# Layer 0 messages of a graph network: one-hots compared with keys that a DMA repeats on all partitions, and four pair buffers in PSUM

### What does this kernel compute?

```python
edge_index = jnp.stack([src, dst])
row, col = (edge_index[0], edge_index[1])
r_vec = edge_attr_tensor[:, :3]
dist = edge_attr_tensor[:, 3:4]
xj0, xj1 = _split(node_features[col])
m0, m1 = _tp(xj0, xj1, dist, r_vec[:, None, :], wm000, wm011, wm101, wm110)
d0, d1 = _lin(xj0, xj1, lm0, lm1)
msgs = _merge(m0 + d0, m1 + d1)
agg = jax.ops.segment_sum(msgs, row, num_segments=N)
...
x = _layernorm(x + layer0(x, edge_index, edge_attr_4, ...))
x = _layernorm(x + layer1(...))
x = _layernorm(x + layer2(...))
x = _layernorm(x + layer3(...))
```

### What does the change do?

The node numbers (`dst`) are also written to DRAM as a plain row, `dst_row`, in the order of the edge records, with -1 behind its end. In each step SyncE now issues, beside the four loads of records, four DMAs that repeat 128 keys of that row on all 128 partitions (four buffers). VectorE compares them with `own`, the node number that each partition stands for in each group, made once ahead of the loop. The spreading products on TensorE are gone, with their PSUM buffers, and the space holds two more pair buffers of gathered rows, four in all, so a pair waits for the pair four before it. The one-hots have four buffers instead of two.

```diff
@@ -103,6 +103,7 @@
         uv_i = net.sb("uv_i", [P, 2, P], I32, c)
         uv_f = net.sb("uv_f", [P, 2, P], F32, c)
         pad_i = net.sb("pad_i", [P, ER], I32, c)
+        no_key = net.sb("no_key", [P, ER], I32, c)
         pad = {w: net.sb(f"pad{w}", [P, n, w], F32, c) for _, w, n in net.pads}
         uv_split = net.sem("uv_split", c)
         ramps_made = net.sem("ramps_made", c)
@@ -117,6 +118,7 @@
         def _(pool):
             pool.iota(ramp_i[:, :], pattern=[[1, P]], base=0, channel_multiplier=0)
             pool.iota(pad_i[:, :], pattern=[[1, ER]], base=E, channel_multiplier=ER)
+            pool.iota(no_key[:, :], pattern=[[0, ER]], base=-1, channel_multiplier=0)
             pool.iota(part_i[:, :], pattern=[[0, 1]], base=0, channel_multiplier=1).then_inc(ramps_made, 1)
 
         @block.vector
@@ -156,7 +158,9 @@
             for rec, w, n in net.pads:
                 sp.dma_start(rec[E:E + n * P, :].rearrange("(p j) w -> p j w", j=n),
                              pad[w][:, :, :]).then_inc(pads_stored, 16)
-            sp.wait_ge(pads_stored, 16 * len(net.pads))
+            sp.wait_ge(ramps_made, 1)
+            sp.dma_start(net.dst_row[E:TOTAL, :].rearrange("(p j) o -> p (j o)", j=ER), no_key[:, :]).then_inc(pads_stored, 16)
+            sp.wait_ge(pads_stored, 16 * len(net.pads) + 16)
 
 
 def prepare_edges(net, ins, rec_dst, scheds, layers, fills, first, tab):
@@ -225,6 +229,7 @@
             moved_summed = net.sem("moved_summed", c)
             first_loaded = net.sem("first_loaded", c)
             first_scaled = net.sem("first_scaled", c)
+            row_stored = net.sem("row_stored", c)
             weights_loaded = net.sem("weights_loaded", c)
             scaled = net.sem("weights_scaled", c)
             x_turned = net.sem("tab_x_turned", c)
@@ -263,6 +268,8 @@
                     sp.dma_start(key_i[t][:, :], ins[t].rearrange("(p c) -> p c", p=EP)).then_inc(keys_loaded[t], 16)
                 for dst, src in first["plain"]:
                     sp.dma_start(dst, src).then_inc(first_loaded, 16)
+                sp.dma_start(net.dst_row[0:E, :].rearrange("(p c) o -> p (c o)", p=E // 400),
+                             ins["dst"].rearrange("(p c) -> p c", p=E // 400)).then_inc(row_stored, 16)
                 sp.dma_start(a4[:, :, :], ins["edge_attr_4"].rearrange("(p c) k -> p c k", p=EP)).then_inc(a4_loaded, 16)
                 load_piece(0)
                 load_piece(1)
@@ -292,6 +299,7 @@
                 for s in range(2):
                     sp.wait_ge(piece_stored[s], 16 * NQ // 2)
                 sp.wait_ge(weights_loaded, 16 * n)
+                sp.wait_ge(row_stored, 16)
 
             n_weights = sum(UP * (w.shape[0] // UP) for lay in layers for _, w in lay["chunks"].values()) \
                 + sum(len(lay["plain"]) for lay in layers)
@@ -476,6 +484,7 @@
 
             raw_rec = net.sb("raw_rec", [EP, 2, GC, RW], F32, c)
             raw_pos = net.sb("raw_pos", [EP, 2, GC], I32, c)
+            raw_key = net.sb("raw_key", [EP, 2, GC], I32, c)
             raw_copied = net.sem("raw_copied", c)
             raw_loaded = [net.sem(f"raw_loaded{s}", c) for s in range(2)]
             pos_ready = net.sem("pos_ready", c)
@@ -493,7 +502,9 @@
                 def load(j, s, free):
                     if free is not None:
                         sp.wait_ge(moves[s], free)
-                    sp.dma_start(raw_rec[:, s, :, :], raw[:, bass.ds((2 * j + s) * GC, GC), :])\
+                    cols = bass.ds((2 * j + s) * GC, GC)
+                    sp.dma_start(raw_rec[:, s, :, :], raw[:, cols, :]).then_inc(raw_loaded[s], 16)
+                    sp.dma_start(raw_key[:, s, :], ins["dst"].rearrange("(p c) -> p c", p=EP)[:, cols])\
                         .then_inc(raw_loaded[s], 16)
 
                 def loads():
@@ -504,7 +515,7 @@
                         load(0, s, None)
                     with sp.Fori(1, EC // GC // 2) as j:
                         for s in range(2):
-                            load(j, s, 16 * GC * j)
+                            load(j, s, 32 * GC * j)
                 if_moved(sp, loads)
 
             @block.scalar
@@ -512,7 +523,7 @@
                 def place(j, s, free):
                     if free is not None:
                         act.wait_ge(moves[s], free)
-                    act.wait_ge(raw_loaded[s], 16 * j + 16)
+                    act.wait_ge(raw_loaded[s], 32 * j + 32)
                     act.activation(raw_pos[:, s, :], pos["dst"][:, bass.ds((2 * j + s) * GC, GC)], ACT.Copy)\
                         .then_inc(pos_ready, 1)
 
@@ -521,15 +532,16 @@
                         place(0, s, None)
                     with act.Fori(1, EC // GC // 2) as j:
                         for s in range(2):
-                            place(j, s, 16 * GC * j)
+                            place(j, s, 32 * GC * j)
                 if_moved(act, all_places)
 
             @block.gpsimd
             def _(pool):
-                if_moved(pool, lambda: scatter_columns(pool, "dst", rec_dst, raw_pos, raw_rec, pos_ready, moves))
-
-
-def scatter_columns(pool, tag, rec, places, recs, ready, scattered):
+                if_moved(pool, lambda: scatter_columns(pool, "dst", rec_dst, raw_pos, raw_rec, pos_ready, moves, net.dst_row,
+                                                        raw_key))
+
+
+def scatter_columns(pool, tag, rec, places, recs, ready, scattered, key_row, keys):
 
     turn = Count(pool, f"{tag}_turn", 0)
     with pool.Fori(0, EC // GC // 2):
@@ -538,10 +550,11 @@
             pool.wait_ge(ready, 1)
             pool.wait_ge(ready, turn.reg)
             for q in range(GC):
-                pool.indirect_dma_start(rec, bass.IndirectOffsetOnAxis(ap=places[:, s, q:q + 1], axis=0),
-                                        recs[:, s, q, :], None).then_inc(scattered[s], 16)
+                to = bass.IndirectOffsetOnAxis(ap=places[:, s, q:q + 1], axis=0)
+                pool.indirect_dma_start(rec, to, recs[:, s, q, :], None).then_inc(scattered[s], 16)
+                pool.indirect_dma_start(key_row, to, keys[:, s, q:q + 1], None).then_inc(scattered[s], 16)
     for s in range(2):
-        pool.wait_ge(scattered[s], 16 * EC // 2)
+        pool.wait_ge(scattered[s], 16 * EC)
 
 
 def spread_stage(net, rec, sched, tab, made):
@@ -552,26 +565,28 @@
 
     nc = net.nc
     erow, trow, tbase = sched
-    SR, SO = 8, 4
+    SR, SO, SK = 8, 4, 4
     NJS, REST = NS // SR, NS % SR
     assert REST % 2 == 0
     with net.stage() as c:
         recs = net.sb("sp_recs", [P, SR, JB, RW], F32, c)
+        keyb = net.sb("sp_keyb", [P, SK, JB, P], I32, c)
+        own = net.sb("sp_own", [P, NC], F32, c)
         rel = net.sb("sp_rel", [P, SR, JB], F32, c)
         side = net.sb("sp_side", [P, 2, JB], F32, c)
         away = net.sb("sp_away", [P, 2, JB], F32, c)
         place = net.sb("sp_place", [P, SR, JB], I32, c)
-        hotT = net.sb("sp_hotT", [P, 2, JB, P], F32, c)
-        by_dist = net.sb("sp_by_dist", [P, 2, 2, D], F32, c)
+        hotT = net.sb("sp_hotT", [P, SK, JB, P], F32, c)
+        by_dist = net.sb("sp_by_dist", [P, 4, 2, D], F32, c)
         cross = net.sb("sp_cross", [P, 2, 2, VD], F32, c)
         prod = net.sb("sp_prod", [P, 2, 2, VD], F32, c)
         to = net.sb("sp_made", [P, SO, JB, BW], F32, c)
-        rel_ps = [net.ps(f"sp_rel_ps{s}", [P, JB * P], c) for s in range(2)]
-        row_ps = [net.ps(f"sp_row_ps{s}", [P, 2, 512], c) for s in range(2)]
+        row_ps = [net.ps(f"sp_row_ps{s}", [P, 2, 512], c) for s in range(4)]
         to_zero = net.sem("sp_to_zero", c)
         rec_loaded = [net.sem(f"sp_rec_loaded{s}", c) for s in range(SR)]
+        key_loaded = [net.sem(f"sp_key_loaded{s}", c) for s in range(SK)]
+        own_ready = net.sem("sp_own_ready", c)
         rel_ready = net.sem("sp_rel_ready", c)
-        rel_spread = net.sem("sp_rel_spread", c)
         hot_ready = net.sem("sp_hot_ready", c)
         rows_done = net.sem("sp_rows_done", c)
         dist_ready = net.sem("sp_dist_ready", c)
@@ -596,48 +611,41 @@
         def at(j, u, d):
             return j + (u + d) // SR, (u + d) % SR
 
+        def pair(u, h):
+            return 2 * (u % 2) + h
+
         @block.sync
         def _(sp):
             def load(j, u):
                 i = SR * j + u
+                if has(j, u, -SK):
+                    sp.wait_ge(hot_ready, i - SK + 1)
                 if has(j, u, -SR):
                     sp.wait_ge(msgs_ready, 2 * (i - SR) + 2)
                 for q in range(JB):
                     e = sp.value_load(erow[0:1, bass.ds(JB * i + q, 1)], min_val=0, max_val=TOTAL - P)
+                    sp.dma_start(keyb[:, u % SK, q, :],
+                                 net.dst_row[bass.ds(e, P), :].rearrange("n o -> o n").broadcast_to([P, P]))\
+                        .then_inc(key_loaded[u % SK], 16)
                     sp.dma_start(recs[:, u, q, :], rec[bass.ds(e, P), :]).then_inc(rec_loaded[u], 16)
```

(49 more changed lines are left out.)

### Where does the old version spend its time?

The page is one execution under the profiler, slowest core; times in us unless marked ns, Lnnn a source line. Parts: engine busy times, 40 slices in busy tenths (PEclk is TensorE's granted clock), DMA queues, the critical chain, the costliest instruction groups (busy, mean ns, idle before and its releaser), DMA issues. The chain is left out here.

```text
span 7828.3 us, 119964 instructions
## 1 busy us (share of the span) xinstructions
PE 5950.1 (76%) x27964; PEld 3643.2 (47%) x27965; DVE 5302.3 (68%) x11131; ACT 2008.3 (26%) x6708; POOL 3526.8 (45%) x3457
## 2 busy tenths in 40 slices
PE   5067777776779998888887777777799976666666
PEld 3034444444655555555554555555555543333334
DVE  9445555555557777999996455555477777778774
ACT  1112222220001111333343333223111114444443
POOL 0045555551000001777774377777300017777772
PEclk9998888888999998999998699889899997888886
DMA  1222222224650000333335233333400002222234
GB/s 49 80 55 67 67 67 67 68 67 142 198 146 10 10 10 19 87 87 87 87 88 63 59 77 77 76 76 77 47 14 14 14 25 75 75 75 76 75 77 61
DMA packets 566797, 525.87 MB, mean 67 GB/s; under 512 B 392158, under 2 KB 476876, under 8 KB 566504
## 3 DMA queue, kind: packets, MB, share of 16 engines
q0 software_dynamic: 165504, 342.48, 17.6%
q1 hardware_dynamic: 397524, 178.52, 9.6%
q10 hardware_dynamic: 3600, 2.46, 0.1%
HBM read 398.22 MB, written 102.25 MB: 64 GB/s over the span
## 5 line engine op out<-in xcount | busy, mean ns | idle before, releaser
L941 POOL DMA_INDIRECT e_rows<-table,e_far x2640 | 2749.7, 1042 | 3137.4 <-PE e_recT_ps L1117 1279.4
L1172 PE MATMUL e_agg_ps<-e_msg,e_hot 128*128 128x385 f32 (+1 forms) x3520 | 1447.8, 561 | 580.2 <-DVE e_msg L1081 468.2
L1172 PEld LDWEIGHTS e_agg_ps<-e_msg,e_hot 128*128 128x128 f32 x3520 | 724.7, 216 | 1208.4 <-issue 914.7
L750 POOL DMA_INDIRECT made<-sp_made,sp_place x808 | 775.7, 960 | 1031.0 <-DVE sp_made L723 819.2
L631 PE MATMUL sp_row_ps<-tab,sp_hotT 128*128 x1616 | 837.4, 660 | 59.8 <-issue 40.0
L1166 PE MATMUL e_agg_ps<-e_msg,e_hot 128*128 128x288 f32 x1760 | 672.5, 468 | 187.5 <-DVE e_msg L1061 169.6
L1621 DVE TENSOR_TENSOR n_even<-n_rep_ps,n_arep 128x2048 f32<-128x2048 f32 x260 | 594.7, 2287 | 203.3 <-PE n_rep_ps L1308 203.0
L1621 DVE TENSOR_TENSOR n_odd<-n_rep_ps,n_arep 128x3072 f32<-128x3072 f32 (+1 forms) x260 | 539.7, 2076 | 159.4 <-PE n_uv_ps L1308 99.5
L619 PE MATMUL sp_rel_ps<-ident,sp_rel 128*128 128x128 f32 x1616 | 260.2, 312 | 406.6 <-DVE sp_rel L674 406.6
L1066 DVE TENSOR_TENSOR e_prod<-e_rows,e_recs 128x384 f32<-128x384 f32 x660 | 401.6, 664 | 226.3 <-DMA e_rows<-table,e_far 224.8
L660 ACT ACTIVATE sp_by_dist<-sp_row_ps,sp_recs 128x160 f32<-128x160 f32 x808 | 274.0, 390 | 1085.9 <-PE sp_row_ps L631 1085.9
(11 more groups left out here) (324 smaller groups left out, 9100.3 us busy)
## 6 DMA issues: line engine op xcount, KB each, us to landing
e_recs<-made SPq DMA_DIRECT2D x220, 400.0 KB
e_rows<-table,e_far POOLq DMA_INDIRECT x2640
e_recs<-rec_dst SPq DMA_DIRECT2D x440, 46.0 KB
sp_recs<-rec_dst SPq DMA_DIRECT2D x808, 11.5 KB
made<-sp_made,sp_place POOLq DMA_INDIRECT x808, 2.4
rec_dst<-dst_piece SPq DMA_DIRECT2D x16, 561.5 KB
n_agg<-acc SPq DMA_DIRECT2D x38, 192.0 KB
a<-in_edge_attr SPq DMA_DIRECT2D x16, 390.6 KB
```

The lines of the kernel that those rows point to most:

```text
L750: pool.indirect_dma_start(made, bass.IndirectOffsetOnAxis(ap=place[:, u, q:q + 1], axis=0), to[:, u % SO, q, :], None).then_inc(stored[u % ...
L941: pool.indirect_dma_start(rows[:, u, q, :], None, table[0:NT * P, :], bass.IndirectOffsetOnAxis(ap=far[:, u, q:q + 1], axis=0))\
L1172: last = pe.matmul(agg_ps[m][:, 0:C], hot[:, m, q, :], msg[:, m, q, 0:C], start=(q == 0), stop=(q == JB - 1))
```

### What were the times without the change?

| | us |
|---|---|
| median of 3 runs | 7790.12 |
| lowest and highest | 7775.79, 7792.29 |
| the profiled execution, its own time | 7830.19 |
| its span in the trace | 7828.3 |

### Did it help?

The edit cost 1.6% of the run time.

| | before, us | after, us |
|---|---|---|
| median of 4 runs | 7782.95 | 7904.13 |
| lowest and highest | 7766.78, 7792.29 | 7898.66, 7919.44 |
| span of the profiled execution | 7828.3 | 7917.7 |

The ratio is 1.0161, with a 95% interval of 1.0136 to 1.0186: the change made the kernel about 121 us slower.

What follows compares the result with a forecast made beforehand. SyncE's issuing was to bound the changed stage: 202 x 6.5 = 1313 us plus a tail of about 20 us, against 1393 us, some 60 us less, with a few us gained in preparation; predicted 7730 us, range 7640 to 7850 us.

Steps and rivals of the forecast that it cites:

- the engines' relay was the limit before: In the stage before, 6.90 us a step, no engine is full; VectorE, TensorE and GpSimd wait for one another's results.
- taking it apart would free about 320 us: By the engines alone, GpSimd 5.0 us and TensorE at most 5.3 us a step, the stage needs about 1070 us.
- SyncE's issuing would become the limit: In the changed stage, SyncE's twice as many loads take about 6.5 us a step, 1313 us for 202 steps.
- a tail of 20 us: At the end of the changed stage, about 20 us added to SyncE's 1313 us of issuing.
- added 0.47 us for the second: On SyncE, a second DMA on the same offset costs at least 0.40 us, with gaps about 0.47 us.
- The forecast had 0.2 us: In SyncE's loop, waits raise a step from 6.3 us to about 6.5 us.
- a second load might cost 0.65 us: On SyncE, a repeated load costs 0.65 us rather than 0.47 us, making a step 7.2 us.
- a load to 128 partitions hold the queue by its packets: On SyncE's queue, a key load's 128 packets of 512 bytes hold it as long as a 0.65 us load would.
- the forecast's way to the slower side: Costlier repeated loads or their packets on SyncE: a step of 7.2 us, stage 1455 us, kernel about 7855 us.
- All slower outcomes together: For the whole kernel, slower by over 0.2%: chance 0.16.
- the other sum: The main forecast of the changed stage: 202 x 6.5 = 1313 us and a tail of about 20 us.
- the removed products and waits would pay: In the stage, spreading products (249.9 us) leave TensorE, their round trip leaves VectorE, and gathers run four pairs ahead.

### Why was the prediction wrong?

**The main cause.** The changed stage is bound by SyncE, the queue that issues the loads. It now issues two loads for each group of up to 128 edges instead of one, and with their register work and with pauses in its loop they take it 7.44 us for a step of four groups. The whole stage, tail included, took 7.55 us a step, against 6.91 us in the kernel before, which was bound by its relay of engines, each waiting for another's result. Two runs show it from both sides. With the key loads (the new ones, which repeat 128 node numbers on all partitions) alone taken out of the changed kernel (its one-hots then pick fixed rows, so its messages are not the wanted ones), the stage fell from 1525 to 1075 us and the kernel to 7482.6 us. With the key loads alone added to the kernel before, and nothing that used them, the kernel rose to 7915.9 us, as slow as the full change at 7904.1 us.

**That the engines' relay was the limit before, and that taking it apart would free about 320 us: right.** The forecast put the engines alone at about 1070 us for the stage, by GpSimd's scatters at 5.0 us a step and TensorE at no more than 5.3 us. Without the key loads the stage took 1075 us, 321 us less than before, and GpSimd filled it (811.5 us busy and 217.9 us of issuing between scatters). That the total is met so closely is in part luck: the 1070 us were TensorE's 5.3 us a step, while what counted was GpSimd's 5.1 us and some 45 us of its waits, 14 us of them ahead of its first scatter.

**That SyncE's issuing would become the limit: right in kind, wrong in size, and the sign of the result hung on the size.** The forecast gave a step 6.5 us on SyncE, and with a tail of 20 us a stage of 1333 us, some 60 us less than before. It took 7.44 us and a tail of 23 us, a stage of 1525 us. The 0.94 us between forecast and measurement has three parts:

- *The cost of a group, 0.42 us a step.* The forecast took 1.10 us for a group with one load, from the head of the stage, and added 0.47 us for the second. At the head that was nearly right: 1.60 us was measured for 1.57. But the head is unrolled and stands ahead of the loop. Inside the loop a group takes 1.67 to 1.68 us, and the trace before had the matching number for one load, 1.17 us from issue to issue at 901.67 and 902.84 us. 4 x (1.675 - 1.57) = 0.42. One second load costs 0.51 us in the loop, of which the DMA instruction is 0.33 us.
- *SyncE's instructions fetched again in each pass, 0.30 us a step.* The forecast had no such term. The body of SyncE's loop grew from 7 to 10 instructions a group, from 224 to 320 for the 32 groups of a pass (eight steps), beside the waits. Since then the instruction behind the branch back starts 2.6 to 3.5 us after it, 2.9 us in the mean, instead of 0.2 us, three instructions in each pass come 0.34 to 0.39 us late, and 82 packets of instructions move in 1000 us where there were none. With a body of half the length the packets and the long pauses were gone, a step took 7.14 us instead of 7.44, and the kernel 7847.3 us instead of 7904.1. The pauses themselves come to more, by estimate ((2.9 - 0.2) + 3 x 0.3) / 8 = 0.45 us a step. The shorter body gave back only 0.30 us, since it has twice as many ends of a pass and takes 1.87 us instead of 1.79 us, in the median, from the last load of a step to the first of the next. The Trainium skill, page "Runtime: NRT & Kernel Launch", section "Instruction fetch mechanics", describes this: an engine's instruction memory is small and refilled in order, and a taken branch whose target isn't among the pages held makes the engine wait for a DMA. The trace agrees in kind, with 2.9 us behind the branch in the mean.
- *The step boundaries and the rest, 0.22 us a step.* With the fetching gone a step is 7.14 us, and its four groups are 4 x 1.68 = 6.72 us. The remaining 0.42 us are the register work of the two waits ahead of each step, which never had to wait for long (about 2 us in the whole stage), the ends of the passes, and single groups that come late. The forecast had 0.2 us.

**That a second load might cost 0.65 us, or a load to 128 partitions hold the queue by its packets (the forecast's way to the slower side): not so.** Its figures, a step of 7.2 us and a kernel of 7855 us, came nearer than the forecast's own, but by neither of its causes: the second load cost 0.51 us. All slower outcomes together were given 16%. The 7855 us also left out the tail of 20 us that the other sum had (with it, 7875 us), and the range ended at 7850 us, below this case. With the key loads cut to one partition, to 1/128 of their bytes, the kernel was not faster but took 7970.2 us, since SyncE then needed 1.80 us a group. The landing time of the full load, 3.2 us, is hidden by the four key buffers. The Trainium skill, page "Perfetto Trace Analysis", section "DMA Instruction — HWDGE (DVE, Sync)", says that the profiled span of such an instruction covers making the descriptors and not the movement of the data. The traces here agree: the issue took 0.33 us with 128 rows and 0.26 us with one, and that span and its neighbours set the pace, not the bytes.

**That the removed products and waits would pay: they were off the path by then.** VectorE's wait for ScalarE's part fell from 388 to 117 us and the spreading products, 250 us of TensorE's work, were gone, but VectorE waited 595 us for records instead. In the kernel before, the last load was issued 54 us ahead of the stage's end (1764.6 and 1818.4 us), so loads ran almost eight steps ahead; in the changed one the last was issued 23 us ahead of it (1920.2 and 1943.6 us). The slack of the loading queue was what the change spent. In the kernel before SyncE waited 1.8 us a step for free buffers; the second loads take 4 x 0.51 = 2.0 us a step and the fetched instructions about 0.45 us, so it did not suffice.

### What carries over to other kernels?

A queue that issues loads is an engine with a budget of its own, though the busy shares don't list it: count its instructions for each step (here 1.17 us for a load with an offset read, 0.51 us for each further load), take the pitch from inside the loop and not from its unrolled head, and compare it with the step before moving work from an engine to a DMA. When a loop's body on one queue grows, look whether instruction packets appear and how long the instruction behind the branch keeps it waiting. And a cheap probe ahead of a rewrite like this is to add only the new loads, unused, to the kernel as it is: here that alone gave 7915.9 us, which is the whole answer.

### What did the runs show of the hardware that I had not expected?

- Cutting a repeated load from 128 partitions to one shortened its issue from 0.33 to 0.26 us only, and the read of an offset from SBUF ahead of it took 0.43 us instead of 0.27. I have no explanation for the latter.
- Less work on TensorE did not raise its clock. Between 500 and 1400 us the granted clock was 0.85 in the kernel before, 0.73 in the changed one, whose TensorE stood idle for 4 to 9.5 us (6 us in the median) ahead of every second step, and 0.98 without the key loads, where it was fed evenly (there with fixed one-hots, so that the data differ too). These rows are of the changed kernel, around 908 us: after 9.5 us of idleness the weight loads come 0.75 us apart, and later in the same run of products 0.38 us. The granted clock was 0.50 from 908.3 to 911 us, the level of 1.2 GHz, and 1.00 from 911.5 to 916 us, the level of 2.4 GHz.

```profile
908.27 7.86 PE L643 MATMUL sp_row_ps<-tab,sp_hotT 128*128 x16 [9.51 <-DVE sp_hotT L706]
...
909.17 0.34 PEld L643 LDWEIGHTS sp_row_ps<-tab,sp_hotT 128*128 128x128 f32 x1 [0.41 <-issue]
...
909.92 0.34 PEld L643 LDWEIGHTS sp_row_ps<-tab,sp_hotT 128*128 128x128 f32 x1 [0.41 <-issue]
...
911.83 0.19 PEld L643 LDWEIGHTS sp_row_ps<-tab,sp_hotT 128*128 128x128 f32 x1 [0.19 <-issue]
...
912.21 0.19 PEld L643 LDWEIGHTS sp_row_ps<-tab,sp_hotT 128*128 128x128 f32 x1 [0.19 <-issue]
```

It cost nothing here, since SyncE set the pace.
